# One block for cross-attention and feed-forward, with the block's opening done tile by tile inside the end of self-attention

## The edit

Cross-attention and feed-forward become one block, `cross_attention_and_feed_forward`, under one scheduler. The norm, the split, the query projection and the scaled identities move into the end of self-attention and are done token tile by token tile between the operations of the rebuilding there. Parts 4 and 5 stay on chip in the place where cross-attention uses them; only parts 0 to 3 go through DRAM. Six of the 15 edges go to ScalarE instead of four. Part 11's 31 operations become entries of VectorE's order in the joint block. The feed-forward is done by token tile: the normed tokens are stationary and 512 weight columns move, the hidden activations are turned by TensorE and split by ScalarE and VectorE, and the scheduler places all of it among the steps of the sums. Buffers are laid over one another (queries and keys give room to the hidden activations).

```diff
+SIGN_STEPS = (2, 4, 7, 9, 11, 13)
...
+            def next_raw_parts():
+                sp.wait_ge(roped, 4 * UNITS)
+                sp.dma_start(w_raw[:, 1, 2 * PART:], a["w"][1, :, 2 * PART:]).then_inc(rest_in, 16)
+            def load_w1():
+                sp.wait_ge(nf4_step, NF4_OPS * ATT_PARTS)
+                sp.dma_start(nf4.space, nf4_out.rearrange("k p n -> p k n")).then_inc(w1_in, 16)
...
+            def stats_of_sum(t):
+                dve.wait_ge(added, TILES * LAST + t + 1)
+                V.bn_stats(stats[:, t, :], x1[:, t, :]).then_inc(stat, 1)
+                dve.wait_ge(stat, 2 * TILES + 2 * t + 1)
+                V.bn_aggr(mv[:, t, :], stats[:, t, :]).then_inc(stat, 1)
+                dve.wait_ge(stat, 2 * TILES + 2 * t + 2)
+                V.tensor_scalar(vare[:, t:t + 1], mv[:, t, 1:2], EPS, None, ALU.add).then_inc(var_eps, 1)
...
+            def norm_sum(t):
+                dve.wait_ge(rstd_done, TILES + t + 1)
+                if t == 0:
+                    dve.wait_ge(k_lo, 2)
+                V.tensor_scalar(xn[:, t, :], x1[:, t, :], mv[:, t, 0:1], rstd[:, t:t + 1], ALU.subtract, ALU.mult).then_inc(xn_done, 1)
...
+            def low_x(t):
+                dve.wait_ge(xh_done, t + 1)
+                V.tensor_tensor(xl[:, t, :], xn[:, t, :], xh[:, t, :].bitcast(F32), ALU.subtract).then_inc(xl_done, 1)
...
+            def take_queries(j):
+                dve.wait_ge(pp_ready, j + 1)
+                if j == 0:
+                    dve.wait_ge(qvT_ready, UNITS)
+                    dve.wait_ge(prob_enz, UNITS)
+                V.scalar_tensor_tensor(q_full[j], po[:, j, :], context.bqk[:, j:j + 1], context.mb[:], ALU.add, ALU.mult).then_inc(pp_done, 1)
...
+            def low_queries(j):
+                dve.wait_ge(hi_done, j + 1)
+                if j == 0:
+                    dve.wait_ge(vx_done, 4)
+                V.tensor_tensor(q_low[:, j, :].bitcast(F32R), q_full[j], q_high[:, j, :], ALU.subtract).then_inc(lo_done, 1)
...
+            def scale_first():
+                dve.wait_ge(part_in[ATT_PARTS % 2], 16 * (ATT_PARTS // 2 + 1))
+                dve.wait_ge(inv_done, ATT_PARTS // PARTS + 1)
+                nf4_scale(nc, ATT_PARTS, wt[:, ATT_PARTS % 2], nf4).then_inc(first_scaled, 1)
...
             gated(LAST)
+            rebuild(7)
+            low_wq()
+            rebuild(1)
+            add_out(LAST, 0)
+            stats_of_sum(0)
+            rebuild(1)
+            norm_sum(0)
+            rebuild(1)
+            low_x(0)
+            rebuild(1)
+            add_out(LAST, 1)
+            stats_of_sum(1)
+            rebuild(1)
+            norm_sum(1)
+            rebuild(1)
+            low_x(1)
+            rebuild(2)
+            take_queries(0)
+            rebuild(1)
+            low_queries(0)
+            take_queries(1)
             rebuild(NF4_OPS * ATT_PARTS)
-            add_out(LAST, 0)
-            add_out(LAST, 1)
+            low_queries(1)
+            scale_first()
...
+            def project_queries(t, j, k):
+                w, x = ((wq_h, xh), (wq_h, xl), (wq_l, xh))[k]
+                pe.wait_ge(xl_done if k == 1 else xh_done, t + 1)
+                if k == 2 and t == 0:
+                    pe.wait_ge(wq_lo, 1)
+                last = mm(po[:, j, :], w[:, t, j * P:(j + 1) * P], x[:, t, :], start=t == 0 and k == 0, stop=t == 1 and k == 2)
+                if t == 1 and k == 2:
...
+            project_queries(1, 1, 0)
+            for j in range(2):
+                project_queries(1, j, 1)
+                project_queries(1, j, 2)
     return context
-STEPS = len(NF4) - 1
...
+        def up(first):
+            if not todo["up"] or todo["up"][0][0] < first:
+                return False
+            m, side = todo["up"][0]
+            if m % len(CHUNKS) == 0 and not seen(t, "low_x", m // len(CHUNKS)):
+                return False
+            if not seen(t, "exponent", *dots[-1]) or not seen(t, "w2_take", len(TURNS) - 1):
+                return False
+            if m > 1 and not seen(t, ("silu", "hidden")[side], m - 2):
+                return False
+            todo["up"].pop(0)
+            c0, c1 = CHUNKS[m % len(CHUNKS)]
...
+        if up(len(CHUNKS)):
+            return True
...
+            return do("dve", t, [("last", k, 0)], LAST_OPS[k], (("last", k), 0.15))
         return False
     def scalar(t):
...
+def cross_attention_and_feed_forward(nc, signals, spent, context, a, x1, ident, identb, step_ident, nf4, carried, w_raw, w1, w2, out, stored):
+    w1_in, q_in = carried
...
+            def take_w3(g):
+                act.wait_ge(w3_ready, g + 1)
+                rows = TURNS[g]
+                nc.scalar.activation(w3[:, rows[0]:rows[-1] + 1, :].rearrange("p r (d q) -> p r q d", q=4),
+                                     ps[:, 1 + g % 2, :].bitcast(BF16)[:, 0:len(rows) * D].rearrange("p (r q d) -> p r q d", r=len(rows), q=4),
+                                     ACT.Copy).then_inc(w3_taken, 1)
...
+            def silu(m):
+                if m == 0:
+                    act.wait_ge(av_done, 4 * QUADS)
+                act.wait_ge(a_ready, m + 1)
+                after(act, hf_done, m - 1)
+                c0, c1 = CHUNKS[m % len(CHUNKS)]
+                nc.scalar.activation(sil[:, m % 2, 0:c1 - c0], up_banks(m)[:, 0, 0:c1 - c0], ACT.Silu).then_inc(sil_done, 1)
...
+            def high_hidden(m):
+                t, n = divmod(m, len(CHUNKS))
+                act.wait_ge(hT_ready, m + 1)
+                c0, c1 = CHUNKS[n]
+                nc.scalar.activation(hh[t][:, c0:c1], pa[:, 0, 0:c1 - c0], ACT.Copy).then_inc(hh_done, 1)
...
+            def root(t):
+                pool.wait_ge(f_eps, t + 1)
+                G.tensor_tensor(frstd[:, t:t + 1], fvare[:, t:t + 1], half_neg[:, 0:1], ALU.pow).then_inc(f_rstd, 1)
+            for t in range(TILES):
+                masked_sum(t)
+                root(t)
         @block.vector
         def _(dve):
...
+            def low_tokens(t):
+                dve.wait_ge(fxh_done, t + 1)
+                V.tensor_tensor(fxl[t], pm[:, 0, :].rearrange("p (c t) -> p c t", c=C), fxh[t].bitcast(F32), ALU.subtract).then_inc(fxl_done, 1)
...
+            def hidden(m):
+                dve.wait_ge(b_ready, m + 1)
+                dve.wait_ge(sil_done, m + 1)
+                after(dve, hT_ready, m - 1)
+                c0, c1 = CHUNKS[m % len(CHUNKS)]
+                V.tensor_tensor(hf[:, m % 2, 0:c1 - c0], up_banks(m)[:, 1, 0:c1 - c0], sil[:, m % 2, 0:c1 - c0], ALU.mult).then_inc(hf_done, 1)
...
+            def low_hidden(m):
+                t, n = divmod(m, len(CHUNKS))
+                dve.wait_ge(hh_done, m + 1)
+                c0, c1 = CHUNKS[n]
+                V.tensor_tensor(hl[t][:, c0:c1], pa[:, 0, 0:c1 - c0], hh[t][:, c0:c1].bitcast(F32), ALU.subtract).then_inc(hl_done, 1)
...
+            def last_part(j):
+                if j == 0:
+                    dve.wait_ge(w1_ready, len(TURNS))
+                    dve.wait_ge(w3_in, 16)
+                else:
+                    dve.wait_ge(last_step, j if j == 1 or j > 27 else j - 1)
+                nf4_operation(nc, CROSS_END, j, part(CROSS_END), nf4).then_inc(last_step, 1)
...
-            take_projection(0)
-            low(0)
-            carry_out(1)
-            take_projection(1)
-            carry_out(1)
-            low(1)
             carry_out(len(vector_order))
         @block.tensor
         def _(pe):
             mm = nc.tensor.matmul
...
+            def up(m, side):
+                t, n = divmod(m, len(CHUNKS))
+                if n == 0:
+                    pe.wait_ge(fxl_done, t + 1)
+                if m == 0 and side == 0:
                     pe.wait_ge(exp_done, PAIRS_OF_QUAD * QUADS)
-                after(pe, w2_taken, g - 1)
-                turn_rows(pd[:, g % 2, :], w_raw[:, 1], TURNS[g]).then_inc(w2_ready, 1)
+                    pe.wait_ge(w2_taken, len(TURNS))
+                after(pe, (sil_done, hf_done)[side], m - 1)
+                c0, c1 = CHUNKS[n]
+                k = 0
+                for x in (fxh, fxl):
+                    for c in range(C):
+                        last = mm(up_banks(m)[:, side, 0:c1 - c0], x[t][:, c, :], (w1, w2)[side][:, c, c0:c1], start=k == 0, stop=k == 2 * C - 1)
+                        k += 1
+                last.then_inc((a_ready, b_ready)[side], 1)
...
+            def turn_hidden(m):
+                pe.wait_ge(hf_done, m + 1)
+                if m == 0:
+                    pe.wait_ge(raw_done, QUADS)
+                else:
+                    pe.wait_ge(hl_done, m)
+                for f in range(blocks_of(CHUNKS[m % len(CHUNKS)])):
+                    last = nc.tensor.transpose(pa[:, 0, f * P:(f + 1) * P], hf[:, m % 2, f * P:(f + 1) * P], ident[:])
+                last.then_inc(hT_ready, 1)
...
+            def down(m):
+                t, n = divmod(m, len(CHUNKS))
+                c0, c1 = CHUNKS[n]
```

(74 more changed lines are left out.)

586 lines of the change are left out of this document (237 added, 349 removed).

## What the kernel has to compute

```python
x = x + attn(layernorm(x), Wq, Wk, Wv, Wg, Wo, Ws1, Ws2, bs2, g_norm_weight)
x = x + xattn(layernorm(x), ctx, mask, mask, Wq, bq, Wk, bk, Wv, bv)
x = x + ffn(layernorm(x), weight1, weight2, weight3)

def xattn(...):   # 16 heads of 16, over 512 positions, 256 channels
    q, k, v = Wq @ target + bq, Wk @ source + bk, Wv @ source + bv
    dot = einsum('bhdt,bhds->bhts', q, k) / 4
    dot = mask * dot - (1.0 - mask) * 1e6
    return einsum('bhts,bhds->bhdt', softmax(dot) * mask, v)

def ffn(x, weight1, weight2, weight3):   # 512 -> 1408 -> 512
    w1, w2, w3 = nf4_roundtrip(weight1), nf4_roundtrip(weight2), nf4_roundtrip(weight3)
    h = silu(x @ w1.T) * (x @ w2.T)
    return h @ w3.T                       # einsum('bsf,df->bsd', h, w3)
```

## Baseline

| what | value |
| --- | --- |
| time before, median of 3 runs | 467.16 us (465.36 to 481.74) |
| the profiled execution's own time | 462.39 us |
| its span on the slowest core (core 1) | 460.8 us |
| spans of the eight cores | 453.5 to 460.8 us |
| mean granted TensorE clock of the cores | 0.915 to 0.934 |
| busy, share of the span | TensorE 383.1 us (83%), VectorE 365.5 (79%), ScalarE 140.7 (31%), GpSimd 43.1 (9%) |
| DMA | 42.15 MB, mean 91 GB/s |

### Profiler output for the unedited kernel

The page is one execution under the profiler, slowest core; times in us unless marked ns, Lnnn a source line. Parts: engine busy times, 40 slices in busy tenths (PEclk is TensorE's granted clock), DMA queues, the critical chain, the costliest instruction groups (busy, mean ns, idle before and its releaser), DMA issues. The chain is left out here.

```text
span 460.8 us, 6538 instructions; the slowest of 8 cores (453.5 to 460.8 us)
## 1 busy us (share of the span) xinstructions
PE 383.1 (83%) x1904; PEld 231.9 (50%) x1904; DVE 365.5 (79%) x533; ACT 140.7 (31%) x219; POOL 43.1 (9%) x58
## 2 busy tenths in 40 slices
PE   1878988499979997999976737999899969858975
PEld 1323467475756675677545323433333313528974
DVE  2367789999999989998799969687897964869851
ACT  0210120011220121013122037346756756813650
POOL 1002000011101110011063020000001000100430
PEclk9997999799999998999979856599999989987998
DMA  8588695932115001200628074700000000000001
GB/s 221 191 229 251 226 313 172 272 141 112 72 36 212 0 1 63 91 2 1 198 42 96 6 196 128 231 1 2 23 3 24 2 23 1 25 0 1 2 0 46
DMA packets 14405, 42.15 MB, mean 91 GB/s; under 512 B 4968, under 2 KB 5680, under 8 KB 11684
## 3 DMA queue, kind: packets, MB, share of 16 engines
q1 hardware_dynamic: 13940, 41.38, 30.8%
q10 hardware_dynamic: 432, 0.36, 0.3%
HBM read 34.95 MB, written 2.55 MB: 81 GB/s over the span
## 5 line engine op out<-in xcount | busy, mean ns | idle before, releaser
L1722 PE MATMUL x_ps<-x_passed,x_step_ident 128*128 128x512 bf16 (+1 forms) x198 | 60.1, 376 | 6.7 <-DVE x_passed L1525 5.2
L928 PE MATMUL a_pj<-a_xT,ae_chunks 128*128 128x256 f32 x256 | 59.1, 387 | 1.7 <-DMA ae_chunks<-in_wqk 1.7
L928 PEld LDWEIGHTS a_pj<-a_xT,ae_chunks 128*128 128x128 f32 x256 | 48.6, 194 | 8.7 <-issue 2.1
L1590 DVE TENSOR_REDUCE x_mx<-x_pm 128x2 f32<-128x1024 f32 x28 | 34.2, 1222 | 10.5 <-PE x_pm L1675 10.3
L1525 DVE TENSOR_SCALAR x_passed<-w_raw 128x1408 bf16<-128x1408 bf16 x66 | 30.9, 518 | 13.5 <-PE x_ps L1722 13.5
L882 PE MATMUL a_pj<-ae_chunks,a_xT 128*128 128x512 f32 x64 | 33.7, 686 | 6.7 <-DMA ae_chunks<-in_wg 4.8
L1722 PEld LDWEIGHTS x_ps<-x_passed,x_step_ident 128*128 128x128 bf16 x198 | 18.3, 98 | 41.0 <-issue 30.0
L1442 ACT ACTIVATE x_E<-x_pd 128x1024 f32<-128x1024 f32 x28 | 28.5, 1019 | 25.5 <-PE x_pd L1695 25.3
L1452 ACT ACTIVATE x_signs<-w_raw,x_middles 128x1408 bf16<-128x1408 bf16 x24 | 34.4, 1461 | 1.7 <-DVE w_raw L138 0.9
L882 PE MATMUL a_pj<-ae_wv,a_xT 128*128 128x512 f32 x64 | 29.2, 602 | 0.0
L166 DVE TENSOR_TENSOR a_pos<-a_pos,a_lev 128x1408 bf16<-128x1408 bf16 x30 | 27.3, 910 | 0.0
(11 more groups left out here) (215 smaller groups left out, 667.4 us busy)
## 6 DMA issues: line engine op xcount, KB each, us to landing
ae_chunks<-in_wqk SPq DMA_DIRECT2D x8, 1024.0 KB, 11.4
ae_chunks<-in_wg SPq DMA_DIRECT2D x4, 1024.0 KB, 9.7
ae_wv<-in_wv SPq DMA_DIRECT2D x4, 1024.0 KB, 8.8
a_wo<-in_wo SPq DMA_DIRECT2D x4, 1024.0 KB, 7.5
a_lev<-in_w SPq DMA_DIRECT2D x3, 704.0 KB, 6.8
a_aw<-in_w SPq DMA_DIRECT2D x3, 704.0 KB, 7.3
a_wt<-in_w SPq DMA_DIRECT2D x5, 352.0 KB, 4.5
weights_scratch<-a_wt SPq DMA_DIRECT2D x5, 352.0 KB, 2.3
```

The source lines that it names most:

```text
L928: last = mm(pj[:, j % 2, b * T:(b + 1) * T], w[:, c, j * P:(j + 1) * P], xT[:, c, :], start=c == 0, stop=c == C - 1)
L1590: V.reduce_max(mx[:, u % 2, at:at + 9:8], score_banks(u, p)[:], AX_X).then_inc(pm_done, 1)
L1722: step = mm(level_sum[:, c0:c1], step_ident[:, j], ring[:, n % (SIGN_SLOTS if signed else STEP_SLOTS), c0:c1], start=j == 0, stop=j == STE ...
```

## Expected

It took the joint stage as bound by TensorE's sums, shortened only at two openings. Terms -2 -7 -3 -2 +3 +2 made about -9 us, with 2 us for wider operands -11 us: 456 us, range 446 to 466 us.

## Measured

Change in run time: -1.6%.

The change takes 457.83 and 457.92 us, against 465.36 to 467.16 us before: a ratio of 0.9838 with a 95% interval of 0.9800 to 0.9876, 1.6% faster. The median of its four runs, 476.75 us, is no measure here, since two of them, at 500.34 and 495.57 us, had one die at a granted clock of about 0.8 and are left out, as one of 481.74 us before and such executions of the experiments are.

The account below looks back on a forecast made before the run.

Parts of the forecast that it names:

- the first opening: From self-attention's last VectorE additions to the first comparison, TensorE nearly idle: comparisons to start about 2 us earlier, no more.
- The feed-forward's opening: Second opening, 401 to 415 us, TensorE busy 7.19 of 14.00 us: one block lets first-tile work fill behind the sums.
- the gap behind the sums: TensorE's wait before the first feed-forward product, which started at 416.51 us: 7 us to be gained.
- 2 us net: Feed-forward terms besides the gap: clock, wider operands and part 11's wait, less turns and new stalls; 2 us gained.
- the norm of the first tile and its products among the sums: At the second opening: with one block, these fill in behind the sums; 7 us taken for the gap.
- the clock: From 415 to 425 us TensorE ran at a granted clock of 0.72: 3 us to be gained.
- wider operands: Wider moving operands in the products: a guessed gain of 2 us.
- the wait on part 11: Feed-forward's wait on part 11, whose operations move to VectorE's slack in the joint stage: 2.10 us to be gained.
- the turns of the hidden activations: Feed-forward: 22 turns, doubled for float operands, to cost an estimated 3 us.
- new stalls: Stalls from the fixed orders of the joint block: an estimated cost of 2 us.
- TensorE's sums as the bound that only the two openings can relax: Joint stage, TensorE busy 75.98 of 80.00 us: shortened only where TensorE idles or has a low clock, at two openings.
- The strongest way to the other side: VectorE, with 31 more operations and hidden splits, starves the sums: 11 us given back and 6 more, 473 us.

## Afterwards

### Why the prediction was right in its total and wrong in its steps

The prediction put the kernel at 456 us, in a range of 446 to 466 us; it took about 458 us. The direction and the range held. That the total came within 2 us is in part luck. The forecast was a gain of 11 us, and the measured 1.6% are about 8 us; a gain of over 2%, which it held likeliest (0.58), did not come, and one within 2% (0.33) did. Two steps missed by more than the total shows, with opposite signs: the first opening lost 3.9 us where 2 us were to be gained, and a stretch for which nothing was forecast gave 4.4 us.

**The feed-forward's opening (forecast: 7 us for the gap behind the sums, 2 us net for all else there): held, the 2 us by terms that cancel.** The gap between the last sum step and the first feed-forward product fell from 9.4 to 1.7 us, the rest from 39.1 to 37.2 us. The main cause of the measured gain is that the feed-forward starts on the first token tile while cross-attention still divides and norms the second: with the first tile's products alone planned behind the second tile's norm, and everything else of the change kept, the stretch from the last sum step to the last product took 48.6 us, where it takes 48.5 us in the kernel before and 38.9 us in the changed one; TensorE's idle time in it was 6.9 us instead of 0.8 us and its granted clock 0.88 instead of 1.00 (medians of the cores). The forecast named the norm of the first tile and its products among the sums; with that norm alone put behind the sums only 3.4 us were lost, and 9.7 us with the early start of the first tile taken away (the two overlap and don't add up). From the kernel before to the changed one TensorE's idle time from the last sum step to the last product fell from 9.9 us to 0.8 us on core 1, and its granted clock there rose from 0.89 to 1.00. The forecast's 2 us net (3 us for the clock, 2 us for wider operands and 2.1 us for the wait on part 11, less 3 us for the turns of the hidden activations and 2 us of new stalls) was not tested term by term in runs, but the traces of core 1 give a size for most of it. The 22 turns (transposes on TensorE) took 3.4 us where 3 us were forecast. The products with the first two weights took 22.5 us instead of 24.3 us: the higher clock and the wider operands gave about 2 us together, where 5 us were forecast. Idle time behind the first of these products fell from 2.5 to 0.1 us: the 2.1 us of the wait on part 11 are in this, and none of the 2 us of new stalls came. So two terms were off by 3 and 2 us and made up for each other in part.

**The first opening (forecast: the comparisons 2 us earlier): wrong.** The stretch from the start of self-attention's last output product to the first score (the first product of queries and keys) grew by 3.9 us, from 28.9 to 32.8 us, and the comparisons started 2.6 us later in it. The forecast saw that the queries stand behind the load of the four stored parts, but gave that no price. In the changed kernel this load waits until VectorE has ended the rebuilding, at 279.9 us instead of 263.9 us, because VectorE does the norm, the splits and its share of the query projection first; the six query copies are issued behind it, at 280.5 us, hold the sync engine 3.7 us and so the end of the block, and move behind 1.4 MB. With the copies issued ahead of the load the opening fell to 28.5 us and the ratio to the kernel before from 0.984 to 0.972 (0.967 to 0.978). The forecast also took VectorE as full there. It was not: on the slowest core it stood idle 3.64 us in front of the first addition, waiting for the output product (median of the cores 2.3 us). With four rebuilding operations more ahead of that addition the opening fell by 3.0 us and the ratio to 0.978 (0.973 to 0.984, which overlaps the change's own 0.980 to 0.988). So the loss lies in two orders on one chain. What the move is worth with both put right stays open, as they were not run together; with either one alone the comparisons started 25.9 and 25.4 us into the stretch, against 25.7 us before, so no run shows the forecast 2 us.

The page "DMA: Bandwidth & Descriptors" of the Trainium skill says, in its section "Two DMAs through the same engine are not ordered", that within one queue of one DMA engine descriptors start in order but are pipelined. This case agrees: with the load ahead, the copies' first packet started 4.9 us after the first copy was issued, when 478 of the load's 512 packets had started and 34 had not, and 1.2 us after it in the kernel before and with the copies issued first. The first score came 5.2 us after the sixth copy was issued behind the load (284.3 to 289.5 us), and 2.2 us after it in the kernel before, where that load had been issued 8.9 us ahead of the first copy.

**TensorE's sums as the bound that only the two openings can relax: too narrow.** From the first score to the last step of the NF4 sums the kernel also gained 4.4 us, which was in no term. TensorE stood idle 8.9 us in that stretch before and 6.2 us after. That ScalarE takes the sign against six of the 15 edges instead of four, which the forecast left out, is worth about 3 us: put alone into the kernel before, six signs gave a ratio of 0.9927 (0.9892 to 0.9962) and 2.7 us from the first score to the last product, and the changed kernel with four signs was 3.3 us longer there. In both runs work also moved across the last sum step, so these 3 us are not shown to lie in the sums alone, and the rest of the 4.4 us was not isolated.

**The end of the kernel: not in the sum.** Behind the last product the span now takes 7.0 us instead of 5.1 us. GpSimd clears 56 semaphores there, behind the last store, instead of 23, since the kernel before cleared others inside its feed-forward block; these clears take 3.6 us instead of 1.6 us. With that list cleared twice the end took 11.7 us.

**The strongest way to the other side (VectorE starves the sums): not seen.** With part 11 in the joint stage TensorE's idle time during the sums fell from 8.9 to 6.2 us.

In sum: forecast -2 for the opening, -7 and -2 for the feed-forward; measured +3.9, -7.6 and -1.9, with -4.4 during the sums and +2.0 at the end that the forecast did not have: -8.1 us in all, as medians of the cores.

### What to carry to other kernels

When two stages are merged, ask which tile of the later one can start while the earlier one still finishes the next tile: here taking that away cost 9.7 us, and putting the norm alone back behind the sums 3.4 us. When an opening is moved under other work, follow every transfer of it in its queue: a copy that is ready early but is issued behind a large load that waits for something else can lose more than the move gains, here 4.3 us. And an engine that seems full can still stand idle at one in-order wait; look at what lies behind that wait and could have gone first.

### What the runs showed of the hardware

Clearing semaphores is not free: 56 more clears on GpSimd at the end of the program took 4.3 to 4.6 us, 0.08 us each. Small transfers wait for a large one ahead of them in the queue: the first packet of six copies of 64 KB started 4.8 to 4.9 us after the first issue when a load of 1.4 MB had been issued just ahead, and 1.2 to 1.3 us after it in the kernel before and with the copies issued first. A copy of 64 KB holds the sync engine's issue for about 0.62 us (3.69 us for six), and six of them in front of a block's end held the block here: with the copies issued earlier, the wait in front of the first comparison fell from 2.76 to 0.46 us.
